# Axial attention on eight images: the output projection of the previous image spread over all row steps, three channel groups in each

**Profile.** How to read it: one execution, slowest core, us unless ns; L and a number is a source line. 1 busy time by engine, 2 the same in 40 slices (tenths; PEclk the granted TensorE clock), 3 DMA queues, 4 the chain that set the end, 5 groups by cost and what they waited for, 6 DMA issues and landing times.

```text
span 2845.5 us, 60252 instructions
## 1 busy us (share of the span) xinstructions
PE 2618.0 (92%) x21504; PEld 2386.3 (84%) x21504; DVE 1454.9 (51%) x2443; ACT 807.8 (28%) x1921; POOL 533.4 (19%) x609
## 2 busy tenths in 40 slices
PE   8998999999999999999999899999999999999863
PEld 8997999879998899978989789987899979988531
DVE  2226444574445644466444754448444574446752
ACT  1225222342223422243222422225222342223310
POOL 0001121121211211122111211112121221212330
PEclk9999999999999999999999999999999999999986
DMA  6550799879997799987999779997899878996899
GB/s 217 166 162 30 259 326 329 279 246 315 318 327 265 248 323 320 310 274 251 331 322 316 255 258 322 319 310 246 284 326 332 292 246 311 314 321 228 307 380 393
DMA packets 284130, 809.36 MB, mean 284 GB/s; under 512 B 20992, under 2 KB 21632, under 8 KB 283904
## 3 DMA queue, kind: packets, MB, share of 16 engines
q1 hardware_dynamic: 148736, 537.66, 51.9%
q10 hardware_dynamic: 135168, 268.45, 30.6%
HBM read 537.59 MB, written 268.44 MB: 283 GB/s over the span
## 4 chain that ended last, share of the span: by engine, by line
PE 43%; DMA 25%; issue 21%; DVE 6%; POOL 2%; ACT 1%; SPq 1%; POOLq 0%; DVEq 0%; ACTq 0%
PE psum L389 26%; DMA out<-x 17%; PE psum L374 8%; DMA x<-x 6%; DVE x L704 4%; PE psum L409 2%; POOL pr L321 1%; PE psum L443 1%; PE psum L496 1%; DMA out<-QK 1%; POOL s_hl L297 1%; PE psum L477 1%; PE psum L436 1%; DVE S L777 1%; PE psum L399 1%
## 5 line engine op out<-in xcount | busy, mean ns | idle before, releaser
L389 PE MATMUL psum<-wqkv,x 128*128 128x192 f32 x8192 | 1422.8, 329 | 11.1 <-DMA x<-x 9.9
L389 PEld LDWEIGHTS psum<-wqkv,x 128*128 128x128 f32 x8192 | 1350.7, 191 | 42.5 <-issue 11.3
L704 DVE SCALAR_TENSOR_TENSOR x<-psum,bias_o,x 128x1024 f32<-128x1024 f32 x480 | 615.1, 1283 | 309.6 <-DMA x<-x 175.6
L732 DVE TENSOR_TENSOR QK<-psum,bias_qkv 128x256 f32 (+1 forms) x512 | 216.9, 424 | 778.7 <-PE psum L389 778.7
L374 PE MATMUL psum<-s_hl,wo_hi 128*128 128x512 f32 (+1 forms) x1024 | 472.7, 462 | 130.3 <-DVE x L704 101.7
L589 ACT ACTIVATE pt<-psum 128x128 f32<-128x128 f32 x512 | 141.8, 277 | 1218.4 <-DVE QK L732 1217.0
L374 PE MATMUL psum<-s_hl,wo_lo 128*128 128x512 f32 (+1 forms) x1024 | 417.8, 408 | 0.0
L374 PEld LDWEIGHTS psum<-s_hl,wo_hi 128*128 128x128 f32 x1024 | 200.9, 196 | 199.7 <-DVE x L704 126.2
L276 POOL TENSOR_TENSOR pr<-pr,rs 128x256 f32<-128x256 f32 x128 | 78.5, 613 | 1366.4 <-DVE rs L716 1366.4
L297 POOL TENSOR_TENSOR s_hl<-S_late,s_hl (+1 forms) x182 | 231.7, 1273 | 289.3 <-ACT s_hl L567 245.3
L374 PEld LDWEIGHTS psum<-s_hl,wo_lo 128*128 128x128 f32 x1024 | 202.3, 198 | 24.5
(11 more groups left out here) (40 smaller groups left out, 1743.9 us busy)
## 6 DMA issues: line engine op xcount, KB each, us to landing
x<-x ACTq DMA_DIRECT2D x256, 1024.0 KB, 7.6
x<-x SPq DMA_DIRECT2D x480, 512.0 KB, 6.3
out<-x SPq DMA_DIRECT2D x480, 512.0 KB, 6.9
QK<-x SPq DMA_DIRECT2D x32, 512.0 KB, 9.2
out<-QK SPq DMA_DIRECT2D x32, 512.0 KB, 8.8
wqkv<-wqkv_t SPq DMA_DIRECT2D x1, 384.0 KB, 7.1
V<-wo_t SPq DMA_DIRECT2D x2, 128.0 KB, 8.0
bias_qkv<-qkv_b SPq DMA_DIRECT2D x1, 64.0 KB, 7.0
```

The source lines that it names most:

```text
L389: last = nc.tensor.matmul(bank[p % 2][:, r * 3 * D:(r + 1) * 3 * D], x1[slot][:, k, at:at + W], wqkv[:, k, :], start=(k == 0), stop=(k == ...
L704: nc.vector.scalar_tensor_tensor(out=x_in, in0=ps.rearrange("p a n -> p (a n)"), scalar=bias_o[:, o:o + 1], in1=x_in, op0=ALU.add, op1=ALU ...
L732: nc.vector.tensor_tensor(QK[:, :, bass.ds(s * ROWS + 2 * p, 2), :], bank[p % 2][:, 0:6 * D].rearrange("p (r q d) -> p q r d", r=2, q=3)[: ...
```

**Starting point.**

- time, median of 3: 2846.99 us
- profiled execution: 2847.68 us, span 2845.5 us
- granted TensorE clock, mean: 0.975
- PE busy: 2618.0 us (92%)
- VectorE busy: 1454.9 us (51%)
- 16 DMA engines: 809.36 MB, mean 284 GB/s
- chain that ended last: PE 43%, DMA 25%, issue 21%, DVE 6%
- one `project` matmul: 0.46 us (wo_hi), 0.41 us (wo_lo), mean
- one add onto `x2` (L704): 1.28 us mean, 480 in all
- VectorE idle before L704: 309.6 us, of it 175.6 for DMA x<-x

**Reference program.**

```python
qkv = jnp.einsum('bchw,oc->bohw', x, qkv_w) + qkv_b[None, :, None, None]
q, k, v = jnp.split(qkv, 3, axis=1)
energy_h = jnp.einsum('bqhw,bkhw->bwqk', q, k)
out_h = jnp.einsum('bwqk,bkhw->bqhw', softmax(energy_h, axis=-1), v)
energy_v = jnp.einsum('bqhw,bkhw->bhqk', q, k)
out_v = jnp.einsum('bhqk,bkhw->bqhw', softmax(energy_v, axis=-1), v)
out = gamma * (out_h + out_v)
out = jnp.einsum('bchw,oc->bohw', out, out_w) + out_b[None, :, None, None]
return out + x
```

**Modification.** The 45 first `project` calls of an image (of the 48 that the row stage held) go to steps 1 to 15, three in each, behind parts 0, 1 and 2 of `qkv`; call number `n` is unit `n // 4`, group `n % 4`. The last three (unit 11, groups 1 to 3) stand in rounds 0, 1 and 2 of the channel phase. The adds on VectorE follow the same order. VectorE's loops over rounds, steps and channel rounds become unrolled. ScalarE, GpSimd and SyncE are unchanged.

```diff
+        def beside_of(s):
+            return [divmod((s - 1) * BESIDE + n, OC) for n in range(BESIDE)] if s > 0 else []
...
# TensorE, step
-                    if beside is not None:
-                        project(b - 1, beside, p)
+                    for unit, o in beside[p:p + 1]:
+                        project(b - 1, unit, o)
...
-            def round_of_steps(b, r):
-                for u in range(ROUND):
-                    step(b, r * ROUND + u, u > 0 or later(r), r * BESIDE + u - 1 if u > 0 else None)
...
# TensorE, middle
+                    if second and i < BESIDE:
+                        project(b - 1, *beside_of(STEPS)[i])
                     if second and i in EARLY_AT:
                         project(b - 1, EARLY, EARLY_AT.index(i))
...
# TensorE, image
-                    for r in range(STEPS // ROUND):
-                        round_of_steps(b, r)
+                    for s in range(STEPS):
+                        step(b, s, s > 0, beside_of(s))
...
# VectorE, step
-                    if beside is not None:
-                        add_x2(b - 1, beside, p)
+                    for unit, o in beside[p:p + 1]:
+                        add_x2(b - 1, unit, o)
...
-                    step(b, s, u > 0 or later(r), r * BESIDE + u - 1 if u > 0 else None, kept)
+                    step(b, s, u > 0 or later(r), beside_of(s), kept)
...
# VectorE, middle
-                for q in (0, 2):
-                    channels(b, 0, q)
-                sums_rows(b, STEPS - 1)
-                for q in (0, 2):
-                    channels(b, 1, q)
-                set_s(b, STEPS - 1, b * KEPT if second else None)
-                for o, i0 in enumerate(EARLY_AT):
-                    with dve.Fori(i0 - 1, i0 + 1) as i:
-                        for q in (0, 2):
-                            channels(b, i, q)
-                    if second:
-                        add_x2(b - 1, EARLY, o)
+                for i in range(NCG // 4):
+                    for q in (0, 2):
+                        channels(b, i, q)
+                    if i == 0:
+                        sums_rows(b, STEPS - 1)
+                    if second and i < BESIDE:
+                        add_x2(b - 1, *beside_of(STEPS)[i])
+                    if i == 2:
+                        set_s(b, STEPS - 1, b * KEPT if second else None)
+                    if second and i in EARLY_AT:
+                        add_x2(b - 1, EARLY, EARLY_AT.index(i))
...
# VectorE, image
-                    round_of_steps(b, 0)
-                    with dve.Fori(1, STEPS // ROUND) as r:
+                    for r in range(STEPS // ROUND):
                         round_of_steps(b, r)
```

More of the change, by code:

```diff
@@ L529, in image @@
                 if second:
-                    for r in range(STEPS // ROUND):
-                        round_of_steps(b, r)
+                    for s in range(STEPS):
+                        step(b, s, s > 0, beside_of(s))
                 else:
                     for s in range(STEPS):
-                        step(b, s, s > 0, None)
+                        step(b, s, s > 0, [])
                 middle(b, second)
@@ L837, in image @@
                 if second:
-                    round_of_steps(b, 0)
-                    with dve.Fori(1, STEPS // ROUND) as r:
+                    for r in range(STEPS // ROUND):
                         round_of_steps(b, r)
                 else:
-                    step(b, 0, False, None)
-                    with dve.Fori(1, STEPS) as s:
-                        step(b, s, True, None)
+                    for s in range(STEPS):
+                        step(b, s, s > 0, [])
                 middle(b, second)
```

**Forecast.** TensorE was taken to bound the row stage; its waits sum to 71 us over seven images, of which 14 to 28 us and some more stay, so 50 us come off: 2796 us, range 2770 to 2826.

**Effect.** The kernel now needs 3.3% less time.

The kernel after takes 2751.53 us (median of 4 runs, 2746.33 to 2756.01), the kernel before 2846.64 us (median of 4 runs, 2841.82 to 2849.72) in the same measurement: a ratio of 0.9667, 95% interval 0.9645 to 0.9689. The profiled execution took 2756.01 us, with a span of 2753.5 us.

The account below looks back on a forecast made before the run.

Parts of the forecast that it names:

- TensorE's wait for the add onto `x2`: Row stage, third step with a unit of each round: a projection waits, 10.2 us an image, 71 us in seven images.
- A step with three groups: Row stage after the change: each step holding three projections should take 15.6 us.
- the time that the chain has: Row stage: from the add that starts SyncE's chain to the add that needs its load, forecast at 21.6 us.
- the fixed length of the chain: SyncE's store, next unit's first store and load behind it: 23.1 us, about 1.5 us too long once a round.
- 0.5 to 1 us of wait in each round: Row stage: wait remaining after a part without a projection hides about 1 us; 14 to 28 us in all.
- the place that I named: Add of unit 2, group 0, in part 2 of step 3, where the chain is longest against its 21.6 us.
- traffic without a calm step: Row stage: some more wait stays because DMA traffic is now even and has no calm step; no separate size given.

**Why the prediction was right on the direction and too small on the size.**

The forecast was 2796 us, 50 us less, within 2770 to 2826; measured are 2751.53 us, 95 us less.

**The main cause.** TensorE's wait for the add onto `x2` is gone, and with it TensorE's slower work behind each wait; the row stage fell from 260.8 to 246.8 us in each of seven images. Before the change the add waited once in each round of four row steps for its load of `x`, and the load for a chain on SyncE: the store of a unit's last group, the first store of the next unit, then the load. Over the 28 rounds of the seven row stages this chain took a median of 23.1 us from the first issue to the landing of the load; with bunched projections the add comes 19.8 us behind that issue when nothing waits. Evenly spread, the chain took 18.0 us, and the add came after 21.4 us. So the time grew by 1.6 us, nearly to the 21.6 us that were forecast, and the chain shrank by 5.1 us, which was not forecast.

That a chain of the same links becomes shorter with less traffic beside it was shown by leaving the projections bunched and halving the loads for q, k and v: it took 15.1 us, the waits vanished as well, and the time fell from 2823.25 to 2746.05 us. What the even spread shortens is mainly one link, the first store, from 8.3 to 4.1 us (medians; the second store went from 7.5 to 7.4 us, the load from 5.7 to 5.0 us). It is now issued in the first part of a step, behind a stretch without a projection, with a median of 1536 KB of other transfers under way instead of 2048 KB. That this is the reason is read from the trace; no run isolates it.

The sum over a step points the same way, but it is not the whole: three row steps of four asked the DMA engines for 6.3 MB in 16.5 us (2.1 MB of x for q, k and v, and 2.1 MB each way for the unit), which is 381 GB/s, where they moved 347 to 351 GB/s in stretches with a share of 0.98 to 1.01; an even step asks 5.2 MB in 15.6 us, 336 GB/s. Even steps still ran at a share of 0.95 to 0.97, and the chains at their other places still began with stores of 8.1 us (7.7 and 8.7 us before); these chains took 21.5 and 22.7 us and cost nothing, because the adds there come some 26 us later. Nor does SyncE's order of stores and loads decide alone: moving each load one group later cost 71 us with bunched projections, and with even ones the time stayed at 2753.61 us.

**Right: what ends.** I put the gain on TensorE's wait for the add onto `x2`, 10.2 us in each image from the rows of one, 71 us in all. It was 9.0 us in the mean, 63 us in all, and is 0. A step with three groups was forecast at 15.6 us and takes 15.60 us; the time that the chain has was forecast at 21.6 us and is 21.4 us.

**Wrong: the step that failed is the fixed length of the chain.** I carried the 23.1 us of a store, a store and a load over from the bunched steps, set them against 21.6 us of time, and left 0.5 to 1 us of wait in each round, 14 to 28 us in all. At the place that I named the chain took 18.0 us, with nothing changed in SyncE's code, so no wait was left: its durations belonged to what else was under way when they were measured. Over the whole program the median of a store fell from 6.9 to 6.3 us and that of an `x2` load from 6.3 to 5.7 us. I let some more of the wait stay for traffic without a calm step, and nothing stayed; the step without a unit was not calm, its DMA share was 1.01.

**Missed: the order on VectorE in the channel phase.** I had no term for it. The rewritten loop puts the last copy into S behind the channel copies of round 2, where it stood ahead of them and made TensorE wait 1.4 us in each of eight images. That move alone was measured at 11.2 us (2834.45 to 2823.25 us). With it alone the channel phase fell from 24.6 to 22.9 us; the three projections that came there then cost their full 2.8 us, so in the whole change it is 1.1 us longer. I read the diff there for the projections and not for what passed what.

**Missed: the clock behind a wait.** In the kernel before, one projection waited 3.25 us for the add and the granted clock had a mean of 0.60 in the stretch of 4 us behind it; the 16 matmuls of the q, k, v part took 4.43 us there and 2.76 us just ahead of the wait, as TensorE's instructions of that stretch show (start us, us, line, what, idle time ahead):

```profile
1147.33 2.76 PE L389 MATMUL psum<-wqkv,x 128*128 128x192 f32 x16
1153.35 0.50 PE L374 MATMUL psum<-s_hl,wo_hi 128*128 128x512 f32 x1 [3.25 <-DVE x L704]
...
1154.39 4.43 PE L389 MATMUL psum<-wqkv,x 128*128 128x192 f32 x16
```

The stretch behind the wait, and then the whole row stage of that image, before and in the run with bunched projections and half of the loads for q, k and v (us, busy time and instructions of PE, PEld, DVE, ACT and POOL, granted clock, DMA share, GB/s):

```profile
1153.60:1157.60 4.00, 4.00 (x15) 3.82 (x15) 1.30 (x2) 0.28 (x1) 0.00 (x0) 0.60 0.80 225
...
968.10:1230.00 261.90, 251.07 (x1688) 236.50 (x1686) 118.79 (x189) 60.21 (x149) 46.81 (x52) 0.99 0.90 305
...
942.00:1190.90 248.90, 248.29 (x1690) 235.03 (x1686) 119.12 (x189) 60.22 (x149) 46.81 (x52) 1.00 0.77 257
```

Six of these q, k, v parts took 3.46 to 4.75 us in the seven row stages before, where the median is 2.76 us, and none did after. For the same projections TensorE was busy 251.2 us in the mean row stage before and 248.4 us in the run where nothing waited: 2.7 us an image, 19 us in all, that a row of idle time does not show. So a wait is worth more than its length. The Trainium skill has the two levels under "TensorE: Matmul & The Clock Gate" (Part 1: The HAM clock gate): 2.4 GHz while busy, 1.2 GHz after idling. The trace agrees in so far as the mean of 0.60 behind this wait lies between the two.

**Open.** Unrolling VectorE's loops alone gave a ratio of 0.9963 (0.9939 to 0.9986) to the kernel before, about 11 us, with nearly the same row stages (260.1 us); I cannot show from the trace what it is, and the runs of the kernel before scatter from 2828.76 to 2859.78 us in that measurement. The forecast had nothing for it. Of the 95 us, 11 then go with the loops, 11 with the move of the copy and 72 with the spread itself.

**What to carry to other kernels.**

Where a wait ends on a DMA, look at the DMA share of the stretch and at what else is under way when each transfer of the chain is issued: with a share near 1 here, the durations in the chain were not fixed, and shifting work within the same total shortened the one that counted. Not every transfer gained: the median load for q, k and v went from 7.6 to 8.0 us. Compare the chain with the time that it is given at the same place, for all rounds and not for one. Work out the bytes that each step asks against what the engines move at a share of 1, step by step and not as a mean: here the mean over a row stage was 305 GB/s before and 319 GB/s after, and the lower one was the one that waited. When a loop is rewritten, list which instruction has passed which on each engine, since that can be worth as much as a term of the sum.

**What the runs showed of the hardware.**

- The same 512 KB transfer is not one duration. In the row stages of the kernel before, a store issued with nothing else under way took 2.7 us; with 1024, 1536, 2048 and 2560 KB of other transfers under way at its issue the medians were 4.9, 6.6, 7.5 and 8.2 us. The bytes at the issue are not all of it: in the kernel after, the median with 1536 KB was 3.9 us. With half of the loads for q, k and v left out, the median of an `x2` store fell from 6.8 to 4.8 us and of an `x2` load from 6.2 to 4.9 us, though these are issued on SyncE and the ones left out on ScalarE. The Trainium skill says under "DMA: Bandwidth & Descriptors" (Issuing engines are not separate DMA queues) that DMAs from either engine run on the same 16 DMA engines and interleave; the trace agrees with it by these medians.
- A DMA share of about 1 is no fixed rate: the row steps moved 347 to 351 GB/s at 0.98 to 1.01, and the last stores of the kernel after, when all engines had ended, 420 GB/s at 1.03 (a stretch of the kernel before, then that of the kernel after, columns as above):

```profile
1013.60:1032.50 18.90, 16.77 (x113) 15.48 (x111) 9.24 (x14) 2.90 (x9) 1.17 (x2) 1.00 0.98 347
...
2728.00:2732.00 4.00, 0.00 (x0) 0.00 (x0) 0.00 (x0) 0.00 (x0) 0.00 (x0) 0.50 1.03 420
```

- An order of SyncE that issues each load only two groups ahead of its add costs 71 us with an add in each part of three steps (2916.73 against 2845.76 us), and nothing measurable with three adds and a pause in each step (2753.61 against 2751.53 us).
